# A four-layer graph network: node groups passed on early in the opening, VectorE's work rearranged in two edge loops

## The diff under test

Five things. In the opening, the nodes go through normalisation, transpose, product and eviction group by group; the bias is added by VectorE in the eviction and no longer by a matmul of its own, three PSUM banks take the products and not two, and the table is stored in two parts. The empty records are written, and `p_before` and `base` computed, only where the edges come unsorted (they come sorted here). In the loops, bin numbers are fetched without the range check. In the first loop VectorE's stages stand in another order. In the second loop the one-hot `hot` is made by ScalarE as relu(1 - (target - column)^2) and no longer by VectorE's comparison, and the column numbers no longer lie in PSUM.

```diff
@@ opening, ScalarE
-            for bins in groups:
-                for a in bins:
-                    ins = act.activation(g.H[:, a, :], g.X[:, a, :], ACT.Relu, bias=g.std[:, a:a + 1],
-                                         scale=g.var[:, a:a + 1])
-                ins.then_inc(s_h, 1)
-            for n, bins in enumerate(groups):
-                act.wait_ge(s_t, n + 1)
-                act.copy(ht[:, bins[0] * P:(bins[-1] + 1) * P], p_t[n % 2][:, 0:len(bins) * P]).then_inc(s_tc, 1)
-            for n, bins in enumerate(groups):
-                act.wait_ge(s_m, n + 1)
...
-                act.copy(stage[:, here, :], made[:, :, 0:HID1])
-                act.copy(g.dst0[:, here, :], made[:, :, HID1:P]).then_inc(s_mc, 1)
+            for n in range(len(groups) + 1):
+                if n < len(groups):
+                    for a in groups[n]:
+                        ins = act.activation(g.H[:, a, :], g.X[:, a, :], ACT.Relu, bias=g.std[:, a:a + 1],
+                                             scale=g.var[:, a:a + 1])
+                    ins.then_inc(s_h, 1)
+                if n:
+                    bins = groups[n - 1]
+                    act.wait_ge(s_t, n)
+                    act.copy(ht[:, bins[0] * P:(bins[-1] + 1) * P],
+                             p_t[(n - 1) % 2][:, 0:len(bins) * P]).then_inc(s_tc, 1)
@@ opening, SyncE
-            sp.wait_ge(s_emp, 2)
-            sp.dma_start(as_blocks(rec_d_dram), g.rec_d[:].rearrange("p (k t) w -> p k (t w)", t=HALF_TILES)
-                         ).then_inc(s_em, 16)
...
-            sp.wait_ge(s_em, 16)
-            sp.wait_ge(s_mc, len(groups))
-            sp.dma_start(g.tab0.rearrange("(a n) f -> n a f", a=N_BINS), stage[:]).then_inc(s_row, 16)
+            table = g.tab0.rearrange("(a n) f -> n a f", a=N_BINS)
+            for n in (3, len(groups) - 1):
+                bins = slice(0 if n == 3 else 16, groups[n][-1] + 1)
+                sp.wait_ge(s_mc, n + 1)
+                sp.dma_start(table[:, bins, :], stage[:, bins, :]).then_inc(s_row, 16)
@@ opening, VectorE
+            def keep_nodes(n):
...
+                v.tensor_copy(stage[:, here, :], made[:, :, 0:HID1])
+                v.tensor_tensor(g.dst0[:, here, :], made[:, :, HID1:P],
+                                g.bias0[:, HID1:P].unsqueeze(1).broadcast_to(wide), ALU.add).then_inc(s_mc, 1)
@@ opening, TensorE
-                    pe.matmul(bank, g.ones[0:1, :], g.bias0[0:1, :], start=True, stop=False)
-                    mm = pe.matmul(bank, ht[:, a * P:(a + 1) * P], g.w0[:], start=False, stop=True)
+                    mm = pe.matmul(p_m[n % 3][:, (a - bins[0]) * P:(a - bins[0] + 1) * P],
+                                   ht[:, a * P:(a + 1) * P], g.w0[:], start=True, stop=True)
@@ all loops, halves_of
-            values[:] = nc.values_load_multi_w_load_instructions(where, [engine], min_val=0, max_val=most)[1]
+            values[:] = nc.values_load_multi_w_load_instructions(
+                where, [engine], min_val=0, max_val=most,
+                skip_runtime_bounds_check_because="the table is clipped to this range where it is made")[1]
@@ first loop, VectorE
-            unrolled([(0, localize), (0, make_hot_t), (0, bring_dst), (4, nm_relu), (2, make_hot),
-                      (5, add_sum(nc, v, g, g.bin_d, p_sum, D + 1, 1, s_sum, s_acc, s_tick))],
+            unrolled([(5, add_sum(nc, v, g, g.bin_d, p_sum, D + 1, 1, s_sum, s_acc, s_tick)), (4, nm_relu),
+                      (0, localize), (0, make_hot_t), (0, bring_dst), (2, make_hot)],
                      source_words(v, g, s_ord, s_res, s_src), 4)
@@ second loop, ScalarE
+            def measure_gap(k, q, b):
+                ge(act, s_hot, k - 1)
+                tick(act, s_tick)
+                for t in range(TILES):
+                    ins = act.activation(gap[b % 2][:, t, :], g.iota[:], ACT.Square, scale=-1.0,
+                                         bias=g.rec_d[:, bass.ds(k * TILES + t, 1), 1].bitcast(F32))
+                ins.then_inc(s_gap, 1)
+
+            def make_hot(k, q, b):
+                act.wait_ge(s_gap, k + 1)
+                ge(act, s_sum, k - 3)
+                act.activation(hot[b % 4][:], gap[b % 2][:], ACT.Relu, scale=-1.0, bias=1.0).then_inc(s_hot, 1)
...
-                           (6, at_end(to_lanes)), (9, at_end(weight)), (19, keep_sum), (21, at_end(fade_exp))], WIDE)
+                           (6, at_end(to_lanes)), (9, at_end(weight)), (14, measure_gap), (15, make_hot), (19, keep_sum), (21, at_end(fade_exp))], WIDE)
@@ second loop, VectorE
-            def make_hot(k, q, b):
-                ge(v, s_sum, k - 3)
-                v.tensor_tensor(hot[b % 4][:], iota.unsqueeze(1).broadcast_to([P, TILES, P]), rec_f(g.rec_d, k),
-                                ALU.is_equal).then_inc(s_hot, 1)
...
-                         (8, at_end(subtract)), (16, message), (16, make_hot), (19, at_end(fades)),
+                         (8, at_end(subtract)), (16, message), (19, at_end(fades)),
                          (20, at_end(scale)), (28, add)], WIDE)
```

More of the change, by code:

```diff
@@ L223, in block_tables @@
     yield v.sem_inc(s_row, 1)
[L224 to L228, removed]
     yield
@@ L492, with positions @@
 SORT_K = N_BLOCKS // 2
-def positions(v, ch, sort, pos_i, s_pick, s_pos):
+def positions(v, ch, sort, pos_i, s_mm, s_pick, s_pos):
+    v.wait_ge(s_mm, 2)
+    ch.do(v.tensor_tensor(sort.base[:], sort.upto[:], sort.blocks[:], ALU.subtract))
+    ch.do(v.tensor_scalar(sort.base[:], sort.base[:], float(HALF), -1.0, ALU.mult, ALU.add))
+    ch.do(v.tensor_tensor(sort.base[0:SORT_P, :], sort.base[0:SORT_P, :], sort.p_before[0:SORT_P, 0:N_BINS],
+                          ALU.add))
     for a in range(N_BINS):
@@ L559, in opening @@
         eps = c.sb("eps", [P, 1])
-        sort.p_pos, sort.p_before, sort.p_total, sort.p_tab = (c.ps(n) for n in ("pos", "before", "total", "tab"))
+        sort.p_pos, sort.p_total, sort.p_tab = (c.ps(n) for n in ("pos", "total", "tab"))
         sort.p_place = [sort.p_pos, sort.p_tab]
-        p_t, p_m = [c.ps(f"t{n}") for n in range(2)], [c.ps(f"m{n}") for n in range(2)]
+        p_t, p_m = [c.ps(f"t{n}") for n in range(2)], [c.ps(f"m{n}") for n in range(3)]
+        sort.p_before = p_t[0]
         s_dst, s_src, s_next, s_z, s_v, s_cnt, s_mm, s_flag, s_recs, s_out, s_emp, s_em, s_done, s_sc, s_id, s_vu, \
@@ L600, in _ @@
             sp.wait_ge(s_out, 16)
-            sp.wait_ge(s_em, 16)
-            sp.wait_ge(s_mc, len(groups))
-            sp.dma_start(g.tab0.rearrange("(a n) f -> n a f", a=N_BINS), stage[:]).then_inc(s_row, 16)
+            table = g.tab0.rearrange("(a n) f -> n a f", a=N_BINS)
[3 more added lines that the diff above has]
+                sp.dma_start(table[:, bins, :], stage[:, bins, :]).then_inc(s_row, 16)
             sp.wait_ge(s_node, 16 * len(loads))
-            sp.wait_ge(s_row, 16)
+            sp.wait_ge(s_row, 32)
             sp.wait_ge(s_flag, 1)
@@ L608, in _ @@
             with sp.If(unsorted > 0):
+                sp.wait_ge(s_emp, 2)
+                sp.dma_start(as_blocks(rec_d_dram), g.rec_d[:].rearrange("p (k t) w -> p k (t w)", t=HALF_TILES)
+                             ).then_inc(s_em, 16)
                 sp.wait_ge(s_sc, 16 * SORT_J)
@@ L637, in _ @@
             ins.then_inc(s_std, 1)
+            act.wait_ge(s_std, 1)
+            act.activation(g.std[:], g.var[:], ACT.Sqrt, scale=1.0 / D, bias=eps[:]).then_inc(s_std, 1)
             act.wait_ge(s_src, 16)
             act.copy(recs[:, :, 0], src_i[:]).then_inc(s_recs, 1)
-            act.wait_ge(s_std, 1)
-            act.activation(g.std[:], g.var[:], ACT.Sqrt, scale=1.0 / D, bias=eps[:]).then_inc(s_std, 1)
             act.wait_ge(s_rstd, 2)
-            for bins in groups:
-                for a in bins:
-                    ins = act.activation(g.H[:, a, :], g.X[:, a, :], ACT.Relu, bias=g.std[:, a:a + 1],
-                                         scale=g.var[:, a:a + 1])
-                ins.then_inc(s_h, 1)
-            for n, bins in enumerate(groups):
-                act.wait_ge(s_t, n + 1)
-                act.copy(ht[:, bins[0] * P:(bins[-1] + 1) * P], p_t[n % 2][:, 0:len(bins) * P]).then_inc(s_tc, 1)
-            for n, bins in enumerate(groups):
-                act.wait_ge(s_m, n + 1)
-                made = p_m[n % 2][:, 0:len(bins) * P].rearrange("p (a f) -> p a f", f=P)
-                here = slice(bins[0], bins[-1] + 1)
-                act.copy(stage[:, here, :], made[:, :, 0:HID1])
-                act.copy(g.dst0[:, here, :], made[:, :, HID1:P]).then_inc(s_mc, 1)
+            for n in range(len(groups) + 1):
[9 more added lines that the diff above has]
+                             p_t[(n - 1) % 2][:, 0:len(bins) * P]).then_inc(s_tc, 1)
         @block.vector
@@ L663, in _ @@
             v.memset(eps[:], EPS)
-            v.memset(g.bias0[:, 0:HID1], 0.0)
             v.tensor_copy(g.we1_row[EDGE_D:IN_D, :], g.ident[EDGE_D:IN_D, EDGE_D:IN_D]).then_inc(s_z, 1)
```

(67 more changed lines are left out.)

## What the kernel has to compute

```python
h = relu(layernorm(x))
# layer 0: edge MLP
edge_in = concat([h[src], h[dst], edge_attr])                 # 128 + 128 + 64
edge_msg = relu(relu(edge_in @ We1 + be1) @ We2 + be2)
node_msg = relu(relu(concat([h[dst], edge_msg]) @ Wn1 + bn1) @ Wn2 + bn2)
x = x + h + segment_sum(node_msg, dst)
# layer 1: attention, 4 heads, with the maximum of each target taken off
e = elu(s_src[src] + s_tgt[dst], 0.2)
ex = exp(e - segment_max(e, dst)[dst])
x = x + segment_sum(ex / segment_sum(ex, dst)[dst] * xp[src], dst)
# layer 2: attention with 8 heads; layer 3: 16 relations
```

## The kernel as it stood

| what | before |
|---|---|
| time, median of three | 5009.35 us |
| profiled execution, its span | 5033.62 us, 5031.8 us |
| busy share PE / DVE / ACT / POOL | 69% / 56% / 20% / 65% |
| opening, 63 to 126 us: PE busy | 32.97 us, TensorE clock 0.50 |
| first loop, 500 to 1000 us: PE, DVE, ACT, POOL busy | 456.99, 319.18, 188.50, 331.47 us, TensorE clock 0.95 |
| second loop, 1900 to 2400 us: the same | 383.77, 344.39, 84.87, 349.78 us, clock 0.53 |
| third loop, 3100 to 3500 us: POOL busy | 305.71 us in 310 gathers |
| third loop's gathers, all 832: busy, idle before them, of it issue | 813.6, 253.6, 250.4 us |
| fourth loop's gathers, all 832: the same | 803.8, 257.5, 227.5 us |
| ScalarE, square of 128x128 with a bias, in the opening | 388 ns each |

### One profiled run, no edit

One profiled execution on the slowest core, in us unless ns is written; L12 is line 12 of the kernel. 1 busy time (PEld: TensorE's weight loads), 2 busy tenths in 40 slices (PEclk: granted clock), 3 DMA queues, 4 the chain that ended last, 5 costly groups with the idle time before them and its releaser, 6 DMA issues. The chain is left out here.

```text
span 5031.8 us, 89393 instructions
## 1 busy us (share of the span) xinstructions
PE 3496.0 (69%) x18874; PEld 2811.4 (56%) x18874; DVE 2828.2 (56%) x8555; ACT 1003.1 (20%) x3587; POOL 3291.4 (65%) x3348
## 2 busy tenths in 40 slices
PE   3989999999647777777763888778876543444433
PEld 2555555555447777777753778778773333333333
DVE  4566666655536666766776666666555433333332
ACT  3333333334211111111111222222221100000000
POOL 2766666666267767666732777777771477777776
PEclk7999999999755555555555555655567655555555
DMA  8445444444043333433411223332223422222222
GB/s 75 100 91 95 84 81 84 78 82 73 5 116 100 96 94 97 95 95 91 98 33 41 64 66 75 83 81 74 56 55 117 131 53 51 52 53 53 53 53 56
DMA packets 543241, 381.31 MB, mean 76 GB/s; under 512 B 360336, under 2 KB 495290, under 8 KB 539563
## 3 DMA queue, kind: packets, MB, share of 16 engines
q1 hardware_dynamic: 436392, 193.84, 17.3%
q0 software_dynamic: 106496, 184.24, 16.5%
HBM read 327.50 MB, written 35.53 MB: 72 GB/s over the span
## 5 line engine op out<-in xcount | busy, mean ns | idle before, releaser
L1032 POOL DMA_INDIRECT mlp_row<-tab,mlp_index x832 | 818.3, 984 | 476.6 <-ACT mlp_index L1023 248.4
L1032 POOL DMA_INDIRECT gat_row<-tab,gat_index x832 | 833.6, 1002 | 336.7 <-issue 231.0
L1032 POOL DMA_INDIRECT att_row<-tab,att_index x832 | 813.6, 978 | 253.6 <-issue 250.4
L1032 POOL DMA_INDIRECT rel_row<-tab,rel_index x832 | 803.8, 966 | 257.5 <-issue 227.5
L1424 PE MATMUL rel_ps_sum<-rel_row,rel_hot 128*128 128x128 f32 x1664 | 425.3, 437 | 648.1 <-DMA rel_row<-tab,rel_index 630.9
L1424 PEld LDWEIGHTS rel_ps_sum<-rel_row,rel_hot 128*128 128x128 f32 x1664 | 370.2, 327 | 703.7 <-DVE rel_hot L1449 384.8
L1641 PE MATMUL gat_ps_sum<-gat_row,gat_hot 128*128 128x136 f32 x1664 | 432.1, 438 | 241.3 <-DVE gat_hot L1709 153.8
L1843 PE MATMUL att_ps_sum<-att_row,att_hot 128*128 128x136 f32 x1664 | 420.8, 431 | 198.8 <-DVE acc L1335 194.9
L1641 PEld LDWEIGHTS gat_ps_sum<-gat_row,gat_hot 128*128 128x128 f32 x1664 | 374.2, 320 | 263.2 <-DVE gat_hot L1709 115.1
L1843 PEld LDWEIGHTS att_ps_sum<-att_row,att_hot 128*128 128x128 f32 x1664 | 374.9, 320 | 235.3 <-DVE acc L1335 230.1
L1335 DVE TENSOR_TENSOR acc<-acc,rel_ps_sum 128x128 f32 x416 | 119.6, 288 | 623.0 <-PE rel_ps_sum L1424 561.0
(11 more groups left out here) (284 smaller groups left out, 5906.0 us busy)
## 6 DMA issues: line engine op xcount, KB each, us to landing
mlp_aim<-in_dst SPq DMA_DIRECT2D x416, 128.0 KB
gat_aim<-in_dst SPq DMA_DIRECT2D x416, 128.0 KB
mlp_row<-in_edge_attr SPq DMA_DIRECT2D x416, 64.0 KB
tab<-n_stage SPq DMA_DIRECT2D x25, 1024.0 KB
mlp_row<-tab,mlp_index POOLq DMA_INDIRECT x832
gat_row<-tab,gat_index POOLq DMA_INDIRECT x832
att_row<-tab,att_index POOLq DMA_INDIRECT x832
rel_row<-tab,rel_index POOLq DMA_INDIRECT x832
```

Source lines behind the costliest of these rows:

```text
L1032: gp.indirect_dma_start(rows[n][b][:, t, :], None, tables[n], bass.IndirectOffsetOnAxis(index[b][:, n, t:t + 1], axis=0)).then_inc(s_g[b], 16)
```

## Forecast, written ahead of the run

Each stage had its own limit: the opening its loads, the first loop TensorE, the second GpSimd's gathers, the last two gathers and issue. 5009 - 25 - 70 - 70 = 4845 us, range 4760 to 4945.

## Timing with the edit

Change in run time: -4.0%.

| | before | after |
|---|---|---|
| median, us | 5004.84 (4 runs, 4998.07 to 5012.24) | 4808.81 (4 runs, 4799.41 to 4812.4) |
| ratio after / before | | 0.9603, 95% interval 0.9589 to 0.9618 |
| span of the profiled execution, us | 5031.8 | 4810.7 |
| instructions | 89393 | 82491 |

The kernel became 3.97% faster. The spans of the two profiled executions lie 221 us apart and the medians 196 us: the profiled execution of before was itself slower than its timed runs, by 21 us or more. What follows on single stages is read from spans, and the medians and ratios carry the verdicts.

The account below looks back on a forecast made before the run.

Parts of the forecast that it names:

- The first loop, counted at -70 us: First loop: VectorE's addition of the sums put first in its step, with cheaper fetches, returns most of TensorE's wait; 70 us.
- The bound on the first loop: First loop: TensorE is the limit and waits 43.0 us in 500 for VectorE's addition; at best 100 us of about 1,180.
- The floor of gathers: Second loop: GpSimd's gathers and their issue fill 5.15 of 5.75 us a block; reaching that floor would give 125 us.
- The second loop, counted at -70 us: Second loop: VectorE sheds 0.68 us a block, TensorE waits 64.0 us for the one-hot; 70 us counted of the floor's 125.
- The durations of ScalarE's work: Second loop: four squares and a relu add about 2.2 us a block to ScalarE's 0.98, which fits in the period.
- The warning that ScalarE would come late: Second loop: ScalarE late to exponentials and index copies, loop at 6.4 us a block, kernel about 5050 us; slower given 0.04.
- The opening, counted at -25 us: Opening: without bias matmuls and empty records, with groups started once normalised, the weight loads set the end; about 25 us go.
- The last two loops are full of gathers: Third and fourth loops: full of gathers and issue, so cheaper fetches there give nothing.

## Looking back

### Why the prediction was right in sum and wrong in its parts

The prediction was 4845 us with a range of 4760 to 4945; the kernel took 4808.81. The sum came within 36 us partly by luck: in the profiles the first loop gave 51 us more than was counted, the opening 16 more and the second loop 30 less. The main cause of the measured outcome is one it gave no term of its own: the range check that VectorE no longer runs in its fetches of bin numbers. Left out alone in the kernel before, on all engines, it makes the kernel 4.4% faster (ratio 0.9557), as much as the whole change (0.9603); left out on VectorE alone, 4.0% (0.9599). Put back into the changed kernel, it leaves a gain of 1.5% (0.9847). The shorter opening, which the changed kernel has on top, is given back by its two rewrites in the loops: 41 us against 24 and 22.

- **The first loop, counted at -70 us for a new order of VectorE's stages "together with cheaper fetches".** The loop fell from 1203.2 to 1082.0 us. The step that failed is the cause: the new order was to bring the gain, with the fetches as a help. With the old order put back and the cheap fetches kept, the loop took 1057.6 us; with the new order kept and the check put back, 1180.3 us. The fetches are worth 1203.2 - 1054.3 = 149 us alone, and the order then costs 24 us.
- **The bound on the first loop.** TensorE waited for VectorE's addition of the sums for 43 us in 500, so at best 100 us of the loop were to be had. This took TensorE's busy time for fixed. It was not: before, 85 blocks had 457 us of TensorE time in 500 at a mean clock of 0.95, 5.38 us a block; with the fetches cheap and the old order, 3928/40 = 98.2 blocks had 500 us at 1.00, 5.09 us a block. 5.38 x 0.95 is 5.11, so the higher clock accounts for the shorter time. With the waits gone the clock was back as well.
- **What holds the first loop now.** With the fetch alone cheap, GpSimd's gathers and their issue fill the window (381.7 + 120.0 of 500 us), and TensorE shows 500.00; which of the two is the limit no run tells. The floor of gathers that the prediction drew for the second loop stood close by in the first as well.
- **The second loop, counted at -70 us for taking the one-hot off VectorE.** It fell by 40 us, from 1165.9 to 1125.7. With the comparison back on VectorE and the fetches cheap it took 1103.7 us: the fetches give 62 us and the move takes 22 back. So the step that failed is again the cause. The durations of ScalarE's work were right (2.2 us a block forecast, 2.18 measured; as they overlap, its busy time is 1.6 us a block above that with the comparison on VectorE). The warning that ScalarE would come late and the loop grow to 6.4 us a block was right in kind at most: TensorE's longest wait for ScalarE's copies of the sums is 3.5 us with the move and 2.0 us without, and the loop took 5.4 us a block.
- **The parts change sign.** The table has the loops (one profiled execution each) in all four combinations. While the check stands in VectorE's list, the new order and the move each save 23 us. Once it is gone, they cost 24 and 22. The costs are borne out by other runs: with the check left out of VectorE's fetches, the first loop took 1054.3 to 1057.6 us in three kernels with the old order and 1079.8 to 1082.7 in three with the new, and with it left out of all, the second took 1100.9 and 1103.7 us in two with the comparison and 1122.9 to 1125.7 in three with ScalarE's one-hot. The savings are less sure, as each rests on one execution of the kernel before, which took longer than its timed runs.

| loop, us | check kept | check left out |
|---|---|---|
| first, old order | 1203.2 | 1057.6 |
| first, new order | 1180.3 | 1082.0 |
| second, one-hot on VectorE | 1165.9 | 1103.7 |
| second, one-hot on ScalarE | 1143.0 | 1125.7 |

- **The opening, counted at -25 us.** The first sum came 41 us earlier. The step that failed is that the loads on the same queue would set the end. Now that no store of the empty records stands ahead of it, the issue of the edge records' store took 0.30 us; before it stood from 32.93 to 57.4 us, and the loads behind it. The loads are now out at 50.5 us, and the last eviction sets the end at 57. No run changed that store alone, so that it held the queue is argued from the order of the rows.
- **"The last two loops are full of gathers, so cheaper fetches there give nothing."** The fourth loop bears that out (1054.0 and 1058.5 us). The third still lost 13 us (1064.2 and 1051.3), and 1061.1 with the check put back: most of it is the fetch.
- **What stays open.** Why the new order costs: GpSimd's gathers are longer under it. Over the loop's 832 gathers they took 840.5 us with 243.0 us of issue, and with the old order put back 809.4 with 250.8; that is 23.3 us more, and GpSimd is full in both. Why they are longer was not tried. Why ScalarE's one-hot costs the second loop 22 us was not shown either: making it three blocks earlier in twice the buffers left the loop at 1123.7 us, but that run left the squares and the relu in front of ScalarE's copies of the sums, which come 1.7 us later behind them after a long wait and which TensorE waits for. No run kept the opening and the cheap fetches and undid both rewrites; less 24 and 22 us it would take about 4763 us, an estimate.

### What to carry to other kernels

Look for "issue" before an engine that others wait for, and divide it by its count: 50.1 us in 22 times is 2.3 us in one spot of a 5.9 us step, though it is a tenth of the window and no operation is named. Undo each part of a compound change by itself before keeping it: here one argument carried the gain, and two larger rewrites took 24 and 22 us back once that cost was gone. A bound from TensorE's idle time is not a bound when its granted clock is below 1, as the 0.95 here.

### What the runs showed of the hardware

- **A fetch into registers with its range check.** Leaving the check out of VectorE's fetches made 89393 - 85233 = 4160 executed instructions fewer, over 5 x 52 = 260 fetches (for every four of the 208 blocks, two in the first loop and one in each other loop): 16 for a fetch of eight values, and about 2 us of standing each. That is about 0.13 us an instruction, and no row of the profile lists them. The Trainium skill, Advanced Engine Details and Errata, Control Flow Timing, gives about 108 ns for a compare-and-branch; the profile does not list what the 16 instructions are, so no run here shows that they are such.
- **TensorE's clock.** In the first loop the granted clock was 0.95 over 500 us while TensorE idled 43 us of them, and 1.00 where it idled for none: between its two levels of 1.2 and 2.4 GHz, these idle spells went with some time below the upper one. Not all do: in the changed kernel it idled 16.6 us there, at 1.00. In the second loop it stayed at 0.50 to 0.53, before, after, and with the comparison back on VectorE.
- **Gathers stretch beside VectorE.** Of the changed kernel's 186 gathers from 500 to 740 us, 127 took 0.94 or 0.95 us and 16 took 1.33 us or more; with the old order back, 146 of 193 and none above 1.29 us. In the rows below a long one lies where VectorE's one-hot and a step of its sort, both on operands in SBUF, stand back to back. GpSimd's timeline and VectorE's, of the changed kernel:

```profile
717.14 0.99 POOL L1054 DMA_INDIRECT mlp_row<-tab,mlp_index  x1 [0.30 <-issue]
718.44 1.41 POOL L1054 DMA_INDIRECT mlp_row<-tab,mlp_index  x1 [0.31 <-issue]
...
717.74 0.68 DVE L1304 TENSOR_TENSOR mlp_hot<-iota,rec_d 128x512 f32<-128x512 f32 x1
718.34 0.68 DVE L394 TENSOR_TENSOR words<-words_in 128x512 f32<-128x512 f32 x1
```

  In the old order the addition from PSUM stands between those two, and the mean gather is 969 ns. The Trainium skill, SBUF — State Buffer, Who interferes with whom, says that a VectorE instruction with two SBUF inputs contends with a GpSimd instruction that reads SBUF. The rows agree in time and place, but the gather at 717.14 us, beside the one-hot alone, took 0.99 us, and no run took one of the two away, so it is not shown to be the cause.
